# Two cross attention stages get a stage of their own: score matmuls on halves of the array, exps over two key tiles, another order of the work

### Which function is being tuned?

```python
# layer 0 (layer 1 is the same with _rope on q and k, and weights without biases)
q_c = _ln(x) @ W_qc + b_qc
kv_c = _ln(context) @ W_kvc + b_kvc
k_c, v_c = jnp.split(kv_c, 2, axis=-1)
q_c, k_c, v_c = ...                     # each to (B, 16 heads, rows, 8)
c_attn_w = jax.nn.softmax(jnp.einsum('bhqd,bhsd->bhqs', q_c, k_c) * scale, axis=-1)
c_attn_out = jnp.einsum('bhqs,bhsd->bhqd', c_attn_w, v_c)
...
x = _L0_xcond_ref(x, ...)               # self attention, full cross attention, MLP
x = _L1_xcond_ref(x, ...)               # self attention, full cross attention, MLP
x = _L2_xcond_ref(x, ...)               # self attention, top-16 cross attention, MLP
x = _L3_xcond_ref(x, ...)               # attention over the context, experts, gate
return x
```

### What does the change do?

Both cross stages are built by a new function with a plan of its own. The ring's score matmuls and the second ones contract over 64 rows, a half of the array each, so that no zeros take part; the two halves write different PSUM banks. A step covers two key tiles (7 steps for 13 tiles), with one exp over up to 1024 elements a partition from two banks; the ring has 3 banks instead of 4, the step scores 4 instead of 2, and the probabilities 3 double buffers instead of 6 single ones. The first two query groups are placed and copied ahead of all scores, the very first copy split between ACT and DVE. The maxima of a unit are sent in 8 pairs at fixed half steps around the unit before, and turned at half step 11 of its 14. The splitting of the maxima goes from DVE to GpSimd. The diff is cut to its core: the copies and splits of the next layer's keys stay as they were but for GpSimd sending them in single operations, one for a step.

```diff
--- before.py
+++ after.py
+class CrossPlan:
+
+    ND = (CT + 1) // 2
+    STEPS = NU * ND
+    PAIRS_AT = (-6, -4, -2, 0, 1, 3, 5, 6)
+    FIRST_AT = {1: (None, None, 0, 2, 3, 5, 7, 8), 2: (10, 11, 12, 14, 15, 17, 18, 20)}
+    TURN_AT = {1: 13}
+    NS = G * len(C_CHUNKS)
+    DVE_READS = ("s", "c")
+
+    def __init__(self, KSTEP):
+        self.pairs, self.after = {}, {}
+        rest = [("qp", 2), ("qp", 3)]
+        keys = [("k", i) for i in range(4 * KSTEP)] + [("v", i) for i in range(4)]
+        self.ring = []
+        self.prologue = [("qp", 0), ("qp", 1)] + [("s", 0, i) for i in range(self.NS)]
+        self.prologue += [("s", 1, 0), ("s", 1, 1), ("m", 0), ("s", 1, 2), ("s", 1, 3)]
+        half = {}
+        for n in range(1, NU):
+            unit = 2 * self.ND * (n - 1)
+            pairs = self.FIRST_AT.get(n) or [unit + at for at in self.PAIRS_AT]
+            for i, at in enumerate(pairs):
+                if at is not None:
+                    half[at] = [("s", n, 2 * i), ("s", n, 2 * i + 1)]
+            half[self.TURN_AT.get(n, unit + 11)] = [("m", n)]
+        half[2 * (self.ND * NG + 3) + 1] = [("c", 0)]
+        half[2 * (self.STEPS + 2) + 1] = [("c", 1)]
+        for item in rest + keys:
+            half[next(at for at in range(1, 2 * self.STEPS, 2) if at not in half)] = [item]
+        assert len(self.prologue) + sum(len(items) for items in half.values()) == NU * self.NS + NU + NG + len(keys) + NQT
+        for k in range(self.STEPS + 4):
+            self.pairs[k], self.after[k] = half.get(2 * k, []), half.get(2 * k + 1, [])
+        self.order = [self.prologue] + [self.pairs[k] + self.after[k] for k in range(self.STEPS + 4)]
...
+def stage_cross(p, layer):
+
+    nc = p.nc
+    key_layer = layer + 1
+    key_rope, key_biased = key_layer == 1, key_layer != 1
+    KSTEP = 2 if key_rope else 1
+    plan = CrossPlan(KSTEP)
+    ND, STEPS, NS, ring = plan.ND, plan.STEPS, plan.NS, plan.ring
+    chunks, NCH, BANKS, NPROB = C_CHUNKS, len(C_CHUNKS), 3, 3
...
+        prob = p.sb("prob", [P, NPROB, 2, 4 * P], F32, ctx)
+        o_sb = p.sb("o_sb", [P, NG, T], F32, ctx)
...
+        ring_ps = p.ps("ring", [P, BANKS, BANK], ctx)
+        x_ps = p.ps("x_ps", [P, 4, BANK], ctx)
+        av_ps = p.ps("av_ps", [P, 4, P], ctx)
...
+            def score(r, n, i):
+
+                qt, t = divmod(n, NG)
+                pl, hf, c = place(i)
+                c0, w = chunks[c]
+                if qt == 0 and i == 0:
+                    pe.wait_ge(g["rout"].sem, g["rout"].at(plan.nth["qp", t]))
+                    if t == 0:
+                        pe.wait_ge(g["q0"].sem, g["q0"].at(1))
+                ring_free(r)
+                rows = slice(HALF * hf, HALF * (hf + 1))
+                nc.tensor.matmul(ring_ps[:, r % BANKS, 0:w], p.q_st[rows, hf, 2 * t + pl, qt * P:(qt + 1) * P], k_st[rows, t, pl, c0:c0 + w],
+                                 start=True, stop=True).then_inc(g["ring"].sem, 1)
+
...
+            def place_queries(r, t):
+
+                ring_free(r)
+                for pl in range(2):
+                    out = ring_ps[:, r % BANKS, pl * T:(pl + 1) * T]
+                    for i in range(PARTS):
+                        last = nc.tensor.matmul(out, p.place[:, 0, i, 2 * t + pl, :], p.q_parts[:, i, :], start=i == 0, stop=i == PARTS - 1)
+                last.then_inc(g["ring"].sem, 1)
+
...
+            def x_scores(k):
+
+                n = k // ND
+                qt, t = divmod(n, NG)
+                if k % ND == 0:
+                    pe.wait_ge(g["rout"].sem, g["rout"].at(plan.nth["m", n]))
+                if k >= 2:
+                    pe.wait_ge(g["exp"].sem, g["exp"].at(k - 1))
+                for jl, j in enumerate(tiles(k)):
+                    for pl in range(2):
+                        for hf in range(2):
+                            rows = slice(HALF * hf, HALF * (hf + 1))
+                            at = (2 * jl + pl) * P
+                            last = nc.tensor.matmul(x_ps[0:C_SIZES[j], 2 * (k % 2) + hf, at:at + P], k_st[rows, t, pl, j * P:j * P + C_SIZES[j]],
+                                                    p.q_st[rows, hf, 2 * t + pl, qt * P:(qt + 1) * P], start=True, stop=True)
+                last.then_inc(g["x"].sem, 1)
+
+            def values(k):
+
+                n = k // ND
+                t = n % NG
+                pe.wait_ge(g["exp"].sem, g["exp"].at(k + 1))
+                if k % ND == 0 and n >= 1:
+                    pe.wait_ge(g["ocopy"].sem, g["ocopy"].at(n))
+                for jl, j in enumerate(tiles(k)):
+                    for head in range(G):
+                        pl, hf = divmod(head, 2)
+                        at = (2 * jl + pl) * P
+                        last = nc.tensor.matmul(av_ps[32 * head:32 * head + VW, n % 4, :], va[0:C_SIZES[j], j, G * t + head, :],
+                                                prob[0:C_SIZES[j], k % NPROB, hf, at:at + P],
+                                                start=j == 0, stop=j == CT - 1, skip_group_check=True)
+                last.then_inc(g["av"].sem, 1)
+
+            for item in plan.prologue:
+                ring_item(item)
+            for k in range(STEPS + 4):
+                if k < STEPS:
+                    x_scores(k)
+                for item in plan.pairs[k]:
+                    ring_item(item)
+                if 2 <= k < STEPS + 2:
+                    values(k - 2)
+                for item in plan.after[k]:
+                    ring_item(item)
+
...
+            def queries_out(r, t):
+
+                act.wait_ge(g["ring"].sem, g["ring"].at(r + 1))
+                for hf in range(1 if t == 0 else 2):
+                    rows = slice(HALF * hf, HALF * (hf + 1))
+                    src = ring_ps[rows, r % BANKS, :].rearrange("p (k c) -> p k c", k=2)
+                    last = nc.scalar.activation(p.q_st[rows, hf, 2 * t:2 * t + 2, :], src, ACT.Copy)
+                last.then_inc(g["rout"].sem, 1)
+
...
+            def expo(k):
+
+                js = tiles(k)
+                size = C_SIZES[js[-1]]
+                act.wait_ge(g["x"].sem, g["x"].at(k + 1))
+                if k >= NPROB:
+                    act.wait_ge(g["av"].sem, g["av"].at(k - NPROB + 1))
+                w = 2 * P * len(js)
+                nc.scalar.activation(prob[0:size, k % NPROB, :, 0:w], x_ps[0:size, 2 * (k % 2):2 * (k % 2) + 2, 0:w], ACT.Exp, scale=HEAD_SCALE).then_inc(g["exp"].sem, 1)
+
...
+            def max_parts(n):
+
+                pool.wait_ge(g["mx"].sem, g["mx"].at(n + 1))
+                if n >= 4:
+                    pool.wait_ge(g["ring"].sem, g["ring"].at(plan.at["m", n - 4] + 1))
+                ops.tensor_copy(mp[:, n % 4, :, 0], mx[:, n % 4]).then_inc(mchain.sem, 1)
+                pool.wait_ge(mchain.sem, mchain.at(3 * n + 1))
...
+            def reduce(n, i):
+
+                pl, hf, c = place(i)
+                if i == 0 and n >= 4:
+                    dve.wait_ge(g["mx"].sem, g["mx"].at(n - 3))
+                    dve.wait_ge(g["m"].sem, g["m"].at(n - 3))
+                dve.wait_ge(g["ring"].sem, g["ring"].at(plan.at["s", n, i] + 1))
+                nc.vector.tensor_reduce(mpart[:, n % 4, 2 * hf + pl, c:c + 1], ring_ps[:, plan.at["s", n, i] % BANKS, 0:chunks[c][1]], AX.X, ALU.max).then_inc(g["red"].sem, 1)
+                if i == NS - 1:
+                    dve.wait_ge(g["red"].sem, g["red"].at(plan.nth["s", n, i]))
+                    nc.vector.tensor_reduce(mx[:, n % 4], mpart[:, n % 4], AX.X, ALU.max).then_inc(g["mx"].sem, 1)
+
...
+            first = plan.at["qp", 0]
+            dve.wait_ge(g["ring"].sem, g["ring"].at(first + 1))
+            src = ring_ps[HALF:P, first % BANKS, :].rearrange("p (k c) -> p k c", k=2)
+            nc.vector.tensor_copy(p.q_st[HALF:P, 1, 0:2, :], src).then_inc(g["q0"].sem, 1)
+            for items in plan.order:
+                for item in items:
+                    if item[0] == "s":
+                        reduce(*item[1:])
+                    elif item[0] == "c":
+                        normalise(item[1])
+
...
@@ -2386,7 +2803,7 @@
                 stage_between(p, layer - 1 if layer else None, layer, vs)
                 stage_attention(p, layer, "self", vs)
             if layer < 2:
-                stage_attention(p, layer, "cross")
+                stage_cross(p, layer)
         stage_last(p)
```

More of the change, by code:

```diff
@@ L1379, in stage_attention @@
         onward.done()
+class CrossPlan:
[29 more added lines that the diff above has]
+        self.order = [self.prologue] + [self.pairs[k] + self.after[k] for k in range(self.STEPS + 4)]
+        self.at, self.nth, self.step, self.n_act, self.n_dve = {}, {}, {}, 0, 0
+        for k, items in enumerate(self.order):
+            for item in items:
+                self.at[item] = len(self.ring)
+                self.ring.append(item)
+                self.step[item] = k - 1
+                if item[0] in self.DVE_READS:
```

(257 more changed lines are left out.)

### Where does the old version spend its time?

The page is one execution under the profiler, slowest core; times in us unless marked ns, Lnnn a source line. Parts: engine busy times, 40 slices in busy tenths (PEclk is TensorE's granted clock), DMA queues, the critical chain, the costliest instruction groups (busy, mean ns, idle before and its releaser), DMA issues. The chain is left out here.

```text
span 791.8 us, 15193 instructions; the slowest of 8 cores (780.7 to 791.8 us)
## 1 busy us (share of the span) xinstructions
PE 605.0 (76%) x6057; PEld 371.6 (47%) x6057; DVE 513.1 (65%) x949; ACT 462.9 (58%) x925; POOL 89.4 (11%) x207
## 2 busy tenths in 40 slices
PE   0588839999988888999989885348667667567997
PEld 0455504655464453555565452124454344444766
DVE  2357318687525547778623634999989999699244
ACT  0337406876853644876754554477766676765533
POOL 4104101910001200410000200000000000000010
PEclk9999959999989999999989998558776877689999
DMA  8133580410002163420000065000000000000000
GB/s 234 49 129 63 104 208 2 93 35 2 2 14 103 80 125 125 66 62 2 2 1 1 1 100 175 0 1 2 1 1 1 1 1 1 1 2 1 2 0 7
DMA packets 18072, 35.64 MB, mean 45 GB/s; under 512 B 2316, under 2 KB 13906, under 8 KB 16978
## 3 DMA queue, kind: packets, MB, share of 16 engines
q1 hardware_dynamic: 18002, 34.68, 17.3%
HBM read 26.34 MB, written 8.33 MB: 44 GB/s over the span
## 5 line engine op out<-in xcount | busy, mean ns | idle before, releaser
L1335 DVE TENSOR_REDUCE mpart<-ring 128x1 f32<-128x400 f32 (+2 forms) x352 | 166.6, 527 | 66.6 <-PE ring L1109 65.7
L1283 ACT ACTIVATE prob<-xa_ps 128x512 f32<-128x512 f32 (+1 forms) x256 | 144.1, 595 | 34.2 <-PE xa_ps L1178 32.6
L1109 PE MATMUL ring<-k_st,q_st 128*128 128x400 bf16 (+2 forms) x352 | 91.5, 327 | 16.5 <-ACT q_st L1262 10.2
L1178 PE MATMUL xa_ps<-q_st,k_st 128*128 128x256 bf16 (+1 forms) x512 | 94.3, 276 | 1.8 <-ACT prob L1283 0.9
L2010 ACT ACTIVATE prob<-xa_ps 128x512 f32<-128x512 f32 (+1 forms) x104 | 60.9, 607 | 29.4 <-PE xa_ps L1708 28.6
L1704 PE MATMUL xa_ps<-neg_id,un 128*128 128x128 bf16 (+1 forms) x416 | 49.5, 253 | 36.6 <-ACT prob L2010 36.6
L1927 ACT ACTIVATE un<-s_sb 128x1601 fp8e4<-128x1601 f32 x31 | 47.6, 1536 | 46.5 <-DVE s_sb L2264 46.3
L1189 PE MATMUL xa_ps<-prob,va 128*9 128x128 f32 (+1 forms) x1664 | 66.6, 274 | 0.0
L1262 ACT ACTIVATE q_st<-ring 64x512 bf16<-64x512 f32 x40 | 23.7, 592 | 68.4 <-PE ring L1132 55.8
L1704 PEld LDWEIGHTS xa_ps<-neg_id,un 128*128 128x128 fp8e4 (+1 forms) x416 | 33.5, 115 | 59.1 <-ACT prob L2010 42.9
L2255 DVE MAX8 mpart<-s_sb 128x8 f32<-128x1601 f32 x32 | 56.7, 1815 | 6.1 <-ACT s_sb L1937 6.0
(11 more groups left out here) (369 smaller groups left out, 931.2 us busy)
## 6 DMA issues: line engine op xcount, KB each, us to landing
k_st<-kc_dram SPq DMA_DIRECT2D x24, 300.2 KB, 9.4
table<-in_rope SPq DMA_DIRECT2D x3, 1601.0 KB, 9.2
kc_dram<-k SPq DMA_DIRECT2D x9, 300.0 KB, 4.4
ctx_t<-in_ctxT SPq DMA_DIRECT2D x3, 800.5 KB, 4.7
w<-in_w SPq DMA_DIRECT2D x1, 2048.0 KB, 8.8
w<-in_w SPq DMA_DIRECT2D x1, 1856.0 KB, 7.9
kc_dram<-k SPq DMA_DIRECT2D x9, 200.0 KB, 4.7
w<-in_w SPq DMA_DIRECT2D x1, 1664.0 KB, 8.6
```

Source lines behind the costliest of these rows:

```text
L1109: nc.tensor.matmul(ring_ps[:, r % BANKS, 0:w], p.q_st[:, hf, 2 * t + pl, qt * P:(qt + 1) * P], k_st[:, t, pl, c0:c0 + w], start=True, stop ...
L1178: last = nc.tensor.matmul(out, k_st[:, t, pl, keys], p.q_st[:, :, 2 * t + pl, qt * P:(qt + 1) * P], start=True, stop=True)
L1283: nc.scalar.activation(prob[0:size, s % NPROB, :], x_ps[0:size, s % XBANKS, :], ACT.Exp, scale=HEAD_SCALE).then_inc(g["exp"].sem, 1)
L1335: nc.vector.tensor_reduce(mpart[:, n % 4, row, c:c + 1], ring_ps[:, r % BANKS, 0:chunks[c][1]], AX.X, ALU.max).then_inc(g["red"].sem, 1)
```

### How fast was the old version?

| what | value |
|---|---|
| time, median of 3 runs | 795.08 us (791.32 to 795.74) |
| the profiled execution: its time, and the span of its slowest core | 793.63 us, 791.8 us |
| busy in the span: PE, PEld, DVE, ACT, POOL | 605.0, 371.6, 513.1, 462.9, 89.4 us |
| first cross stage (layer 0): first and last exp start | 127.31 and 219.45 us |
| second cross stage (layer 1): first and last exp start | 312.25 and 401.70 us |
| 190 to 201 us, inside the first cross stage: PE, DVE, ACT busy | 10.67, 9.34, 8.56 of 11.00 us |
| PE busy, tenths in 40 slices | 0588839999988888999989885348667667567997 |

### Did it help?

New time over old: 0.9703, so faster.

The changed kernel takes 771.15 us (767.12 to 773.34, four runs) against 795.1 us: 0.9703 of the time, 95% interval 0.9663 to 0.9743, so 24 us less. The forecast was 755 us, from 741 to 775.

The account below looks back on a forecast made before the run. PE was taken to bound the cross stages before, DVE (8.1 us a unit) after; units of 8.9 us save 43 us in both stages, heads give back some 1.5 us each, so 40 us less: 755 us, range 741 to 775.

Parts of the forecast that it names:

- That PE sets the pace and that halves overlap: Cross stages: PE sets the pace before; if matmuls on the two halves run beside each other, PE falls to 6.7 us a unit.
- That halves simply halve their matmuls' time: Cross-stage score matmuls: second scores (about 0.23 us a tile) and ring pairs (0.34 us) halve if the halves run together.
- 8.9 us for every unit: Cross stages: DVE and ACT near 8.1 us, coupled through a three-bank ring with gaps, give 8.9 us, saving 2.7 a unit.
- 8.1 were forecast: DVE in a cross-stage unit after the change: sixteen reductions, 7.9 us, with the final maximum 8.1 us; DVE then binds.
- 9.6 us of counted PE work: A unit before: values 3.6, second scores 3.0, ring pairs 2.7 us, with the turn of the maxima 9.6 us of PE.
- ordering around DVE and ACT: A unit before the change, 11.6 us: what is left beyond 9.6 us of pure PE.
- 6.7 us a unit: PE in a cross-stage unit after the change, if matmuls on the two halves run beside each other: about 6.7 us.
- A head 1.5 us longer: Each cross stage's head gives back some 1.5 us: two query groups placed first and GpSimd's slower chain.
- The sum: Whole kernel: 43 us saved in both stages, less some 1.5 us a stage in the heads, is 40 us, so 755 us.
- 43 us were forecast for the exps: Both cross stages: 2.7 us saved on each of eight units, 21.6 us a stage, 43 us in both.
- a low clock: Cross stages: halves overlap under a clock of 0.75, PE binds again at 8.9 us a unit before gaps, perhaps 770 us.

Follow-up runs that it names:

- cheap projections: Changed kernel with the cross stages' f32 key and value projections each replaced by one bf16 matmul of the same width over constants: 762.68 us, 0.9609 of before.

### Why was the prediction right in direction and range, and 16 us too low?

(A unit is 128 queries by 4 heads, timed from its first exp to that of the next; each of the two stages has eight, and the head of a stage is what lies ahead of its first exp. The ring's score matmuls are for the row maxima and come in pairs, one for each half; the second scores are those that the exps read. A double step is two tiles of 128 keys.)

**The main cause.** The kernel became 24 us faster mainly because both kinds of score matmul run on two halves of the array at once. With only that undone, and the new order, double tiles, wide exps and bank layout kept, it took 787.5 us, 16.4 us more (0.9918 of before against 0.9703). All the rest of the change together is worth the other 7.6 us. PE is the limit without the halves: in that 787.5 us kernel it is busy for all of the 38.7 us of the second to fourth unit, and the exps of the two stages take 92.5 and 89.5 us, within 0.6 us of the kernel before (93.1 and 90.0), although the exps are wider and fewer.

**That PE sets the pace and that halves overlap: right.** A double step of two tiles and one ring pair takes 1.45 us of PE with full rows and 1.05 us with halves.

**That halves simply halve their matmuls' time: right only for the complete change.** The prediction took the two kinds as separate terms. With the ring alone in halves the changed kernel took 790.6 us, with the second scores alone 783.3 us, and the kernel before with the ring alone in halves 799.5 us, slower than the 795.1 us it started from. Each change between a 64-row and a 128-row matmul delayed the next by about 0.1 us: from second scores to a ring pair 0.33 us instead of 0.23 and 0.55 instead of 0.46, from a key projection to the scores 0.87 instead of 0.77. A halved pair saves 0.16 us, so two changes around it eat more than that, and one change leaves 0.06. The Trainium skill's "TensorEngine Tiling (Array Packing)", section "Key Properties", says that changing the tiling mode drains the engine; those 0.1 us agree with it. Behind the values the next start came after 0.56 us whichever kind followed, so no such delay shows there. With the changed kernel's ring alone in halves even the saving of 0.06 us a pair was lost: in 17 of 44 pairs of the first stage, counted from its second unit, the second matmul started 0.18 us or more behind the first, 0.06 us after a DVE reduction had ended, and the units stayed as long as with full rows. Whether the new order and layout are needed for the gain is not shown: no run has both kinds in halves in the old order. The Trainium skill's same page, "TensorEngine Tiling (Array Packing)", says under "Gotcha 1: PSUM Pressure" that row tiles may not access one PSUM bank at the same time; the changed kernel writes the two halves to different banks, and no run here tried the opposite.

**8.9 us for every unit: this is the step that failed.** The pace was right where nothing else is in the unit, 8.7 and 8.2 us, with DVE busy for 8.2 of 8.7 (8.1 were forecast). The other units of the first stage took 11.3 to 12.6 us on the slowest core. Over both stages the exps take 84.0 and 80.9 us where eight units of 8.9 make 71.2: 22.5 us missing. The last three units of a stage came out 6.6 us below the forecast in the two stages together, so the others are 29 us above it. Three things make up most of that.

First, the sum left out PE's work for the next layer's keys and values. Those f32 matmuls went through PE before as well, in the 2.0 us between 9.6 us of counted PE work and the 11.6 us of a unit, which the prediction put down to ordering around DVE and ACT; the 6.7 us a unit that were set against DVE's 8.1 did not hold them. The changed kernel's PE timeline shows one key projection between values and second scores:

```profile
164.37 0.62 PE L1597 MATMUL av_ps<-prob,va 128*9 128x128 f32 x16
164.93 0.94 PE L1534 MATMUL ring<-ctx_t,w 128*128 128x400 f32 x2
165.80 0.40 PE L1582 MATMUL x_ps<-q_st,k_st 64*128 64x128 bf16 x8
```

It takes 0.87 us from start to start, and a group of four value tiles 1.1 us, on an engine that works in order: the next exp's scores wait behind it. Two to four of the seven double steps of these units hold such an item, and PE is busy for 10.95 of the third unit's 11.28 us while DVE, at 8.33, idles. With bf16 matmuls of 0.2 to 0.3 us in their place, which leave the next layer's keys and values uncomputed, the kernel took 762.7 us, 8.5 us less, and the second to fourth unit fell from 12.2, 11.3 and 11.8 us to 10.0, 9.6 and 9.8. Unit by unit, those that carried projections lost 6.8 us at full clock in the first stage, which has eight key projections, and 4.5 in the second, which has four: 11 us of the 29. In the kernel's time part of it was lost again in other units. The 0.7 to 1.2 us that such units keep above 8.9 us are not explained.

Second, the combination of the heads' outputs for half of the queries goes in one lump of sixteen f32 matmuls inside the fifth unit. PE and ACT timelines of the changed kernel:

```profile
176.65 2.05 PE L1549 MATMUL ring<-o_sb,sel 128*128 128x128 f32 x16
...
179.07 1.02 ACT L1676 ACTIVATE prob<-x_ps 128x1024 f32<-128x1024 f32 x1 [2.27 <-PE x_ps L1582]
```

ACT waits 2.27 us for scores that stand behind it, once in a stage. With cheap projections the fifth unit still took 11.4 us against 9.8 for the fourth. The second stage shows the lump by itself: its fifth unit has no projection and takes 11.3 us on every core, the sixth 8.7. Their windows in the changed kernel (length, busy us of PE, PEld, DVE, ACT, POOL, granted clock, DMA share, GB/s):

```profile
345.94:357.20 11.26, 10.83 (x194) 6.88 (x192) 9.40 (x19) 7.44 (x11) 0.79 (x4) 1.00 0.18 55
357.20:365.88 8.68, 8.40 (x178) 4.97 (x176) 8.18 (x17) 7.32 (x10) 0.79 (x4) 1.00 0.01 3
```

That makes about 2.5 us a stage, 5 of the 29. It was read from traces; no run took the lump away.

Third, the first unit of a stage takes 13.0 us in the mean of the cores in both stages, 8 of the 29 us: it holds two placements of queries and nearly all reductions of the next unit's maxima, and its length follows the granted clock. It takes 14.1 to 14.4 us on the cores with 0.73 to 0.76, and 12.4 to 12.9 on those with 0.85 to 0.91. With eight warm matmuls ahead of the first turn the clock was 1.00 and the unit 11.6 us everywhere, 1.4 us less, but the head was 1.9 us longer. What sets the 11.6 us, DVE's 9.4 us of work or the placement of the pairs, is left open.

**A head 1.5 us longer: wrong in sign.** It became 1.2 and 1.9 us shorter. The prediction priced two query groups in front and GpSimd's chain, and overlooked that the new turn of the maxima has no warm matmuls before it (matmuls whose results nobody reads, there to keep the clock up). With eight of them put back the head is 17.0 and 15.4 us, against 16.2 and 15.4 before the change. GpSimd's four small operations took 1.03 us, from 121.33 to 122.36, a small price.

**The sum.** 755 us were forecast, from 741 to 775, and 771.15 came. 43 us were forecast for the exps and 18 came; 3 were to be lost in the heads and 3 were gained; outside the two stages the mean spans show 2.9 us less, which the sum did not hold. That the time fell within the range is in part luck: the steps that were right, that PE sets the pace and that halves overlap, give the direction, but the range held the time because it reached down to a gain of half the estimate, and not for a term that was named. The alternative named for its upper part, a low clock, is not what filled it: on the slowest core the granted clock is 1.00 from 130 us to the end of the first stage's exps, and beyond the first units the clock is below 1.00 in one unit of one core. (The slices of the kernel before with clock digits of 5 to 8, which that alternative pointed at, are 25 to 35 when counted from 0, and not 30 to 38.)

### What carries over to other kernels?

Before an engine is called relieved, list everything that goes through its queue in the stretch, not only the work that the change touches: here f32 matmuls of another task, 0.9 us each, cost 8.5 us beside a gain of 24. Row halves paid in full where the neighbouring score matmuls both used them (16.4 us) and brought 4.2 us or nothing where only one kind did, so change all kinds at once and read the start-to-start times at each boundary. Lumps of work on an in-order engine cost the engines behind it directly, even where the mean load is well below the limit.

### What did the runs show that was not expected?

Halving the contraction of half the score matmuls made a kernel bound by PE slower, 799.5 against 795.1 us: 0.1 us at each change ate what the pairs saved, and each head was 2.5 us longer, with a granted clock of 0.50 in its middle part. And matmuls meant to keep the clock up delayed the work behind them by 1.9 us while they gave back 1.4, so that 770.3 and 771.2 us are the same time with and without them.
